# A routed attention-and-experts kernel: token numbers travel with the rows, and the expert stage scatters

**Profile.** One profiled execution on the slowest core, in us unless ns is written; L12 is line 12 of the kernel. 1 busy time (PEld: TensorE's weight loads), 2 busy tenths in 40 slices (PEclk: granted clock), 3 DMA queues, 4 the chain that ended last, 5 costly groups with the idle time before them and its releaser, 6 DMA issues.

```text
span 818.3 us, 13722 instructions
## 1 busy us (share of the span) xinstructions
PE 660.7 (81%) x3248; PEld 460.0 (56%) x3249; DVE 632.7 (77%) x1131; ACT 254.1 (31%) x584; POOL 472.7 (58%) x322
## 2 busy tenths in 40 slices
PE   4999989898898978889752059999999999387774
PEld 3787777677676757667641024444444445265554
DVE  1399999999999889999997526666666667367675
ACT  2013222232222313223112034444444444133431
POOL 3887779788887877897914412122122121577771
PEclk9899999999999989999975569999999999699998
DMA  7010121311213112131112723333333333678783
GB/s 231 1 65 26 33 91 51 110 47 59 97 52 111 39 46 103 45 115 46 39 39 95 277 72 129 130 126 129 128 134 122 129 134 122 182 224 250 242 259 104
DMA packets 57448, 90.67 MB, mean 111 GB/s; under 512 B 7902, under 2 KB 39646, under 8 KB 56383
## 3 DMA queue, kind: packets, MB, share of 16 engines
q1 hardware_dynamic: 44638, 60.31, 21.8%
q0 software_dynamic: 8256, 25.31, 9.9%
q10 hardware_dynamic: 4512, 4.60, 1.6%
HBM read 53.61 MB, written 36.57 MB: 110 GB/s over the span
## 4 chain that ended last, share of the span: by engine, by line
issue 31%; PE 29%; DVE 25%; POOL 10%; DMA 2%; ACT 1%; SPq 1%; DVEq 1%; POOLq 0%; ACTq 0%
DVE ps_o L990 13%; POOL sprod L816 6%; PE ps_kv L577 4%; PE ps_p L577 4%; PE ps_q L577 4%; PE ps_t L577 4%; PE ps_s L577 4%; PE ps_y L577 4%; PE ps_o L563 2%; PE ps_s L486 2%; POOL sprod L750 1%; DVE stats L898 1%; DVE res L881 1%; DVE smax L959 1%; DVE zsum L928 1%
## 5 line engine op out<-in xcount | busy, mean ns | idle before, releaser
L750 POOL TENSOR_TENSOR sprod<-qt,kv 128x4096 f32<-128x4096 f32 x32 | 229.0, 7159 | 63.6 <-ACT qt L646 44.7
L486 PE MATMUL ps_s<-sprod,eye 128*128 128x256 f32 x1024 | 232.4, 386 | 16.3 <-DVE sdiff L969 12.2
L486 PEld LDWEIGHTS ps_s<-sprod,eye 128*128 128x128 f32 x1024 | 195.0, 193 | 50.9 <-issue 18.8
L795 POOL TENSOR_TENSOR w_raw<-xrow,w_raw 128x256 bf16<-128x256 f32 x71 | 47.5, 669 | 179.5 <-ACT w_raw L696 179.5
L990 DVE TENSOR_REDUCE ps_o<-vprod 128x256 f32<-128x4096 f32 x32 | 141.3, 4417 | 0.0
L936 DVE TENSOR_TENSOR vprod<-ps_p,kv 128x4096 f32<-128x4096 f32 x32 | 141.3, 4415 | 0.0
L816 POOL DMA_INDIRECT sprod<-routed_g,pick x64 | 66.1, 1033 | 23.9 <-issue 15.6
L779 POOL DMA_INDIRECT routed_x<-x,posi x64 | 64.7, 1011 | 18.7 <-issue 14.9
L625 ACT COPY ot<-ps_t 128x256 f32<-128x256 f32 x32 | 11.9, 373 | 191.9 <-PE ps_t L505 148.5
L505 PE MATMUL ps_t<-xt,wdown 128*128 128x128 f32 x128 | 24.5, 319 | 37.4 <-DMA xt<-in_xT_dram 28.8
L1110 DVE SCALAR_TENSOR_TENSOR w_raw<-sprod,comb 128x512 f32<-128x512 f32 x32 | 23.9, 748 | 33.8 <-ACT sprod L710 33.8
(11 more groups left out here) (178 smaller groups left out, 1161.8 us busy)
## 6 DMA issues: line engine op xcount, KB each, us to landing
routed_g<-vprod SPq DMA_DIRECT2D x71, 256.0 KB, 2.1
xrow<-routed_x SPq DMA_DIRECT2D x71, 128.0 KB, 2.0
w_raw<-in_w_dram SPq DMA_DIRECT2D x8, 1024.0 KB, 4.8
xtok<-in_x_dram SPq DMA_DIRECT2D x32, 128.0 KB, 2.1
x_dram<-x SPq DMA_DIRECT2D x32, 128.0 KB, 1.7
sprod<-in_b_dram SPq DMA_DIRECT2D x8, 512.0 KB, 9.0
x<-x_dram SPq DMA_DIRECT2D x32, 128.0 KB, 3.5
out_dram<-vprod ACTq DMA_DIRECT2D x8, 512.0 KB, 4.3
```

The source lines that it names most:

```text
L486: mm = pe.matmul(ps_s[:, 0:HG], eye[:], sprod[:, b, k], start=(k == 0), stop=(k == DH - 1))
L750: pool.tensor_tensor(sprod[:, b].rearrange("p d (h g) -> p d h g", h=H), qr, kr, ALU.mult).then_inc(sprod_ready, 1)
L795: pool.tensor_tensor(xsplit[:, jb, 1], xrow[:, jb], xsplit[:, jb, 0], ALU.subtract).then_inc(x_lo_done, 1)
```

**Starting point.**

| what | value |
|---|---|
| median of three runs | 818.81 us (817.76 to 822.27) |
| the profiled execution | 820.14 us, span 818.3 us |
| TensorE matmul busy | 660.7 us (81%) |
| VectorE busy | 632.7 us (77%) |
| GpSimd busy | 472.7 us (58%) |
| ScalarE busy | 254.1 us (31%) |
| first stage, 40 to 400 us | VectorE busy 344.5 of 360 us |
| between the stages, 440 to 470 us | TensorE busy 3.6 of 30 us |
| expert stage, 520 to 660 us | TensorE busy 133.9 of 140 us, GpSimd 30.6 us |
| last stage, 720 to 790 us | TensorE busy 54.1, GpSimd 52.8, VectorE 51.1 of 70 us; DMA share 0.80, 243 GB/s |

**Computes.**

```python
q  = (x @ Wq + bq).reshape(B, T, H, Dh)              # H = 16, Dh = 16
kv = ((x @ Wdown + bdown) @ Wup + bup).reshape(B, T, H, 2 * Dh)
k, v = jnp.split(kv, 2, axis=-1)
att = softmax(jnp.einsum('bthd,btgd->bthg', rope(q), rope(k)) / sqrt(Dh))   # heads against heads of one token
x = layernorm(x + jnp.einsum('bthg,btgd->bthd', att, v).reshape(B, T, D) @ Wout + bout)

gate_scores = softmax(x @ Wg.T)                       # 8 experts
val, idx = top_k(gate_scores, 2); val = val / (val.sum(-1) + 1e-9)
for e in range(8):
    a, b = split(x @ W1[e].T + b1[e])                 # two halves of 512
    out += ((a * sigmoid(b)) @ Wo.T + bo) * comb[..., e]
x = layernorm(x + out)
```

**Modification.** Each routed row gets a 257th word that holds the number of its place in token order. The expert stage keeps it in `xrow` and uses it as the index of an indirect store from GpSimd, so `routed_g` lies in token order and the last stage reads it with plain loads on SyncE's queue. x1 stays in SBUF for all 32 tiles. The tails are padded with rows that carry spare numbers, by SyncE and ScalarE's queue, each one half of the experts. The block table is worked out on 128 partitions and spread by two matmuls. The output product becomes three bfloat16 passes, with `gt` and `wo` split in two halves. The final normalisation moves to ScalarE, the bias of the residual into the expert stage, and all hardware loops are unrolled.

```diff
-        routed_x = nc.dram_tensor("routed_x", (ROWS, D), F32, kind="Internal").ap()
-        x1_dram = nc.dram_tensor("x1_dram", (T, P, D), F32, kind="Internal").ap()
-        routed_g = nc.dram_tensor("routed_g", (NB * BR, HID), F32, kind="Internal").ap()
+        routed_x = nc.dram_tensor("routed_x", (ROWS, XW), F32, kind="Internal").ap()
+        routed_g = nc.dram_tensor("routed_g", (G_ROWS, HID), F32, kind="Internal").ap()
...
         def block_slots(eng, slot):
 
-            for m in range(2):
-                for j in range(3):
-                    slot(m, j, False)
-            with eng.Fori(2, NB // 3) as m:
-                for j in range(3):
-                    slot(m, j, True)
-            for m in range(NB // 3, NB // 3 + 2):
+            for m in range(NB // 3 + 2):
                 for j in range(3):
                     slot(m, j, False)
...
+        def pad_tails(eng, first):
+
+            eng.wait_ge(table_step, 1)
+            for e in range(first, E, 2):
+                end = eng.value_load(tab_end[0:1, e:e + 1], min_val=e * CAP, max_val=e * CAP + N)
+                eng.dma_start(routed_x[bass.ds(end, BR)], pad[:, e:e + XW]).then_inc(tails_padded, 16)
...
# SyncE, expert stage and last stage
-                    if past(3):
-                        sp.wait_ge(x_lo_done, b - 2)
+                    if past(6):
+                        g_out_done(sp, b - 6)
                     src = sp.value_load(tab_row[0:1, bass.ds(b, 1)], min_val=0, max_val=ROWS - BR)
-                    sp.dma_start(xrow[:, jb], routed_x[bass.ds(src, BR)]).then_inc(xrow_in[jb], 16)
-                b, jb, live, past = block_of(m, j, 4, steady)
-                if live:
-                    sp.wait_ge(g_ready, b + 1)
-                    sp.dma_start(routed_g.rearrange("(b p) n -> b p n", p=P)[b], grow[:, jb]).then_inc(g_out[jb], 16)
+                    sp.dma_start(xrow[:, b % 6], routed_x[bass.ds(src, BR)]).then_inc(xrow_in[b % 6], 16)
...
-                        sp.wait_ge(res3_ready, t - U + 1)
-                    sp.dma_start(x1[:, jt], x1_dram[t]).then_inc(xr_in[jt], 16)
+                        sp.wait_ge(mixed, t - U + 1)
+                    sp.dma_start(yg[:, jt], routed_g[0:N * TOPK].rearrange("(s t p) n -> t p s n", s=TOPK, p=P)[t]).then_inc(gathered[jt], 16)
...
# TensorE, last stage
-                    for c in range(CH):
-                        mm = pe.matmul(wo_bank[jt % 2][:, 0:D], gt[:, jt % 2, c * P:(c + 1) * P], wo[:, c],
-                                       start=(c == 0), stop=(c == CH - 1))
+                    n = 0
+                    for gg, w in ((gt_hi, wo_hi), (gt_lo, wo_hi), (gt_hi, wo_lo)):
+                        for c in range(CH):
+                            mm = pe.matmul(wo_bank[jt % 2][:, 0:D], gg[:, jt % 2, c * P:(c + 1) * P], w[:, c],
+                                           start=(n == 0), stop=(n == 3 * CH - 1))
+                            n += 1
...
# GpSimd, first stage: the second copy of a tile goes out after its number was changed
+            def send_second(t):
+
+                pool.wait_ge(sent[0][t % GT], 16 * (t // GT + 1))
+                pool.tensor_copy(x1[:, t, D:XW].bitcast(U32), ids[:, T + t:T + t + 1]).then_inc(id_set, 1)
+                pool.wait_ge(id_set, t + 3)
+                send(t, 1)
...
+                t = m * U + j - 11
+                if 0 <= t < T - GT:
+                    send_first(t)
+                if 0 <= t - 1 < T - GT:
+                    send_second(t - 1)
+                if t == T - GT:
+                    for t in range(T - GT, T):
+                        send_first(t)
+                    for t in range(T - GT, T):
+                        send_second(t)
...
# GpSimd, expert stage
             def block_slot(m, j, steady):
+
+                b, jb, live, past = block_of(m, j, 4, steady)
+                if live:
+                    pool.wait_ge(g_ready, b + 1)
+                    if past(4):
+                        g_out_done(pool, b - 4)
+                    after_waits(pool)
+                    pool.indirect_dma_start(
+                        routed_g, bass.IndirectOffsetOnAxis(ap=xrow[:, b % 6, D:XW].bitcast(U32), axis=0),
+                        grow[:, b % 4], None).then_inc(g_out[b % 4], 16)
 
                 b, jb, live, past = block_of(m, j, 1, steady)
                 if live:
                     pool.wait_ge(x_hi_done, b + 1)
                     if past(3):
                         pool.wait_ge(xrow_t, b - 2)
-                    pool.tensor_tensor(xsplit[:, jb, 1], xrow[:, jb], xsplit[:, jb, 0], ALU.subtract).then_inc(x_lo_done, 1)
+                    pool.tensor_tensor(xsplit[:, jb, 1], xrow[:, b % 6, 0:D], xsplit[:, jb, 0], ALU.subtract).then_inc(x_lo_done, 1)
...
# VectorE, expert stage
+                    if b % 2 == 1 and b // 2 < T:
+                        t = b // 2
+                        dve.scalar_tensor_tensor(out=x1[:, t, 0:D], in0=bo[:], scalar=csum[:, t:t + 1],
+                                                 in1=x1[:, t, 0:D], op0=ALU.mult, op1=ALU.add).then_inc(biased, 1)
```

More of the change, by code:

```diff
@@ L29 @@
 NC = D // P
+XW = D + 1
 H, DH = 16, 16
@@ L42 @@
 ZROW = E * CAP
-ROWS = ZROW + BR
+USED = N * TOPK // BR
+ROWS = ZROW + (NB - USED) * BR
+PADS = E + NB - USED
+G_ROWS = N * TOPK + PADS * BR
 LN_EPS, GATE_EPS = 1e-5, 1e-9
@@ L102, in postln_kernel @@
         comb = sb("comb", [P, T, TOPK])
[L103 to L106, removed]
+        x1 = sb("x1", [P, T, XW])
+        ids = sb("ids", [P, TOPK * T + PADS], U32)
         csum = sb("csum", [P, T])
@@ L160, in postln_kernel @@
         blocks_to = sb("blocks_to", [P, E])
[L161 to L167, removed]
+        room = sb("room", [P, E])
+        passed = sb("passed", [P, E])
+        moved = sb("moved", [P, E])
+        expert_raw = sb("expert_raw", [P, 1])
+        expert = sb("expert", [P, 1])
+        row = sb("row", [P, 1])
+        row_raw = sb("row_raw", [P, 1])
+        diag = sb("diag", [P, 2, P])
+        iota_p = sb("iota_p", [P, 1])
+        warm = sb("warm", [P, 1])
         tab_expert = sb("tab_expert", [P, NB], I32)
@@ L186, in postln_kernel @@
         mhalf3 = sb("mhalf3", [P, GT])
+        shift3 = sb("shift3", [P, 2, GT])
         rstd3 = sb("rstd3", [P, 2, GT])
@@ L253, in postln_kernel @@
         y_ready, ln_step = sem("y_ready"), sem("ln_step")
+        ids_in, id_set, sent = sem("ids_in"), sem("id_set"), [[sem(f"sent{s}{n}") for n in range(GT)] for s in range(TOPK)]
         rstd_ready, x1_ready = sem("rstd_ready"), sem("x1_ready")
         lat_ones, count_consts, consts_in = sem("lat_ones"), sem("count_consts"), sem("consts_in")
-        x1_stored = sem("x1_stored")
         lx_copied, lraw_ready = sem("lx_copied"), sem("lraw_ready")
@@ L262, in postln_kernel @@
         const_set = sem("const_set")
-        scattered = [sem(f"scattered{n}") for n in range(GT)]
-        pos_kept = sem("pos_kept")
         stored = [sem(f"stored{k}") for k in range(2)]
@@ L267, in postln_kernel @@
         w2_in = sem("w2_in")
-        table_step, zeros_set, tails_zeroed = sem("table_step"), sem("zeros_set"), sem("tails_zeroed")
+        table_step, pad_set, tails_padded = sem("table_step"), sem("pad_set"), sem("tails_padded")
         b1_in = sem("b1_in")
-        xrow_in = [sem(f"xrow_in{k}") for k in range(3)]
+        xrow_in = [sem(f"xrow_in{k}") for k in range(6)]
+        wo_in, wo_hi_done, wo_lo_done = sem("wo_in"), sem("wo_hi_done"), sem("wo_lo_done")
         x_hi_done, x_lo_done = sem("x_hi_done"), sem("x_lo_done")
         xrow_t, xt_copied, eye_b_set = sem("xrow_t"), sem("xt_copied"), sem("eye_b_set")
+        tab_mm = sem("tab_mm")
         hidden_ready, gate_biased, lin_biased = sem("hidden_ready"), sem("gate_biased"), sem("lin_biased")
         sig_ready, g_ready = sem("sig_ready"), sem("g_ready")
-        g_out = [sem(f"g_out{k}") for k in range(3)]
-        picked = sem("picked")
+        g_out = [sem(f"g_out{k}") for k in range(4)]
         gathered = [sem(f"gathered{n}") for n in range(U)]
-        xr_in = [sem(f"xr_in{n}") for n in range(U)]
         scaled, mixed, biased = sem("scaled"), sem("mixed"), sem("biased")
-        gt_ready, gt_copied, wo_ready = sem("gt_ready"), sem("gt_copied"), sem("wo_ready")
+        gt_ready, gt_hi_done, gt_lo_done, wo_ready = sem("gt_ready"), sem("gt_hi_done"), sem("gt_lo_done"), sem("wo_ready")
         res3_ready, stats_ready, mv_ready = sem("res3_ready"), sem("stats_ready"), sem("mv_ready")
+        bias_clear, shift3_ready = sem("bias_clear"), sem("shift3_ready")
         veps3_ready, rstd3_ready, out_ready = sem("veps3_ready"), sem("rstd3_ready"), sem("out_ready")
@@ L289, in postln_kernel @@
         CONST_LOADS = 8
-        LATE_LOADS = 3
-        TABLE = 25
+        LATE_LOADS = 2
+        TAB, TABLE = 17, 18
         hidden_bank = [(ps_q, ps_kv), (ps_s, ps_t), (ps_y, ps_p)]
@@ L302, in slots @@
         def slots(eng, slot):
-            for m in range(2):
```

(153 more changed lines are left out.)

124 lines of the change are left out of this document (42 added, 82 removed).

**Forecast.** The prediction took the expert stage as bound by TensorE at 3.06 us a block, lengthened to about 3.85 by GpSimd's store; 818.8 + 45 - 6 - 11 - 3 = 844, given as 842 us, range 806 to 862.

**Outcome.** Slower: a run takes 7.9% more time than it did.

The changed kernel took 885.23 us (median of four runs, 879.25 to 887.83) against 819.7 us before (817.76 to 822.27): a ratio of 1.0787, 95% interval 1.0722 to 1.0852. That is 8% slower, and past the upper end of the range that was given. The profiled execution took 879.25 us, with a span of 877.4; it is the shortest of the four, and the other three had a mean granted clock of 0.911 to 0.918 where it had 0.924.

What follows compares the result with a forecast made beforehand.

Steps and rivals of the forecast that it cites:

- the range that was given: Whole kernel: predicted time 842 us, range 806 to 862; slower 0.73, same 0.05, faster 0.22.
- the term of 53 us, cut to 45, for the expert stage: Expert stage: GpSimd's store ahead of the subtraction lengthens the block period from 3.06 to about 3.85 us, over 71 blocks.
- the 20 us of gains: Set against the expert stage's loss: 6 us between the stages, 11 in the last stage, 3 in the first.
- The start of an indirect transfer after a wait: Expert stage, GpSimd: about 0.33 us to start the indirect store once the product is there, before 0.97 us of transfer.
- the 8 us taken off for unrolled code: Expert stage: unrolled code shortens some gaps, so the loss is perhaps 45 us where the chain gave 53.
- the 3 that were forecast: First stage: stays bound by VectorE; fewer copies and no loop ends give 3 us.
- the 6: Between the stages: eight tail stores, split over two queues, finish under the scatters; less second-send copies, 6 us gained.
- a copy each: Between the stages: the second send of the last four tiles pays one copy each, counted within the 6 us gain.
- the 11: Last stage: without GpSimd's gathers the pace falls from about 3.15 to 2.8 us a tile, 32 x 0.35 = 11 us.
- The other side: Expert stage keeps 3.06 us a block, early hand-over or sooner product; only gains remain, 796 us; faster given 0.22.

**Why the prediction was right in direction and too small.**

**The main cause.** In the changed kernel GpSimd stores each block's product by an indirect DMA and only then subtracts the next block's low half, on which TensorE's transposes wait. The store waits for matmuls that have only just ended, so TensorE's next slot but one depends on its last one. With these two steps exchanged and nothing else changed the kernel took 801.5 us in place of 885.2, and 0.976 of the kernel before. With the store one slot later, still ahead of the subtraction, it took 800.9 us in one run. Put alone into the kernel before, the store made it take 925.9 us, where that kernel takes 820.8; about 70 us of this is the longer period at the full clock (71 x (4.05 - 3.07)), and the rest goes with a fall of TensorE's clock. The prediction named this mechanism from the order of the program.

**The step that was mis-sized: the term of 53 us, cut to 45, for the expert stage.** It measured 74 us. Three errors are in it; the first makes the term too large, the other two make it too small.

1. The chain was closed over one slot. The prediction ran from the transposes of a slot through product, store and subtraction to the transposes of the next, 3.85 us, and took that for the period, since "the loop closes on itself each block". But the product belongs to the matmuls that ended at about the time of those transposes; the chain from their end reaches the transposes of the second slot on, and it closes through TensorE's work in one slot. Twice the period is therefore the tail (end of matmuls to transposes two slots on) plus one slot of TensorE (start of its transposes to end of its matmuls). With the prediction's own figures and the trace of before that is (3.69 + 3.21) / 2 = 3.45 us: 3.69 is 565.01 less the end of the matmuls at 561.32, and 3.21 is TensorE's slot on the mean of 500 to 700 us. The loss would be 71 x (3.45 - 3.06) = 28 us, and the forecast, with the 20 us of gains, about 827 us. That the figure 3.85 lies near the measured 4.09 is luck. The prediction added that deeper buffers do not hide the chain; one slot more of lag, with one row buffer more, did (800.9 us). What shows the loop over two slots is the run in which the load of the expert's number was moved ahead: TensorE's slot fell by 0.73 us, the period by 0.40.
2. The start of an indirect transfer after a wait was taken as 0.33 us from a row that ended in "0.30 <-ACT x". That transfer followed another one at once (the one before ended at 443.57, and it started at 443.88); 0.30 us is the gap between two of them, and ScalarE's write, which ended at 443.55, had only come in about then. After a real wait the traces have 0.82 us: product ready at 602.90, transfer at 603.72. The same trace of before had it too: positions ready at 453.04, transfer at 453.87. This is most of what makes the tail 4.24 us (601.27 to 605.51, and the median of the stretch), worth 0.27 us a block.
3. TensorE's slot was taken as unchanged. On the mean of 500 to 700 us it became 3.74 us, from 3.21, worth 0.27 us a block. The sequencer loads the expert's number between transposes and matmuls. While TensorE has a backlog that is hidden in part or whole: before, the matmuls followed the transposes by 0.46 us on the mean, and in many slots by 0.22. In the changed kernel, where TensorE runs dry, it was 0.98. With the load ahead of the wait it was 0.27, and the kernel took 845.7 us.

Together (4.24 + 3.74) / 2 = 3.99 us; measured were 4.04 in the same stretch and 4.09 over the whole stage, at the end of which the clock fell; 71 x (4.09 - 3.07) = 72 of the 74 us.

Two slips in the working are smaller. The 53 us are 71 x 0.75, while 3.85 less 3.06 is 0.79, which gives 56. And the 8 us taken off for unrolled code did not come: at the full clock a block took 4.05 us with the store alone added and TensorE's loop still rolled, and 4.04 us in the changed kernel with all loops unrolled.

The Trainium skill, "Perfetto Trace Analysis", section "Sequencer Loop", says that sequencers push engine instructions into a queue and execute control instructions themselves. The traces agree: the register load showed least in the kernel before, where TensorE had work queued (0.22 to 0.74 us between transposes and matmuls), and most in the changed one, where it had not (0.67 to 1.17 us). That it can be done while the engine waits for data, if it stands ahead of that wait in the program, took 33 us off the span.

**The gains** were put at 20 us; the spans show 14.9.
- The first stage gained 7.8 us for the 3 that were forecast. The kernel before has one gap of 5.22 us on VectorE with no wait of the trace behind it, where its rolled loop begins the second round:

```profile
283.06 0.42 DVE L1012 TENSOR_TENSOR onorm<-ps_o,zinv 128x256 f32<-128x256 f32 x1
288.71 0.42 DVE L881 TENSOR_TENSOR res<-ps_y,xtok 128x256 f32<-128x256 f32 x1 [5.22 <-issue]
```

  With the store alone added, VectorE's loop still rolled, the gap was there too (4.89 us); the unrolled kernels have none. That unrolling alone removes it was not tried.
- Between the stages 0.8 us came of the 6. The tail stores did finish under the sends: from the end of the last send to the first matmul it took 9.5 us in place of 16.4. But the sends took 6.1 us more, counted from the last row positions (17.6 us in place of 11.5). The first four had to land before the first number was changed, and the second sends each took 2.02 us (457.60 to 459.62) in place of 1.26, as each waits for its copy: 0.20 us of copy and 0.84 us from it to the transfer. The price of "a copy each" left out the start after a wait, the same figure as in point 2.
- The last stage gained 6.3 us of the 11. The pace before was put at 3.15 us a tile and measures 3.05 (VectorE's mixing, first to last tile); after, it is 2.86 where 2.8 was forecast: 31 x 0.19 = 6 us. Most of what is missing is thus the pace of before, which had been put too slow. Without the gathers VectorE stood idle for 19.5 us waiting for ScalarE's scaling, which in every fourth slot stands behind 2.07 us of normalisation that the change moved there. What that costs was not tried.

**The other side** that was named, an indirect instruction that hands over early or a product that is ready sooner, so that the stage keeps its 3.06 us a block and 796 us remain, did not come: the product was no sooner (1.63 us after the end of its matmuls, 1.62 in the figures of before) and the instruction held GpSimd for 0.98 us. The time near it, 801.5 us, is what the exchanged order gives.

**What to carry to other kernels.**

- A step put into an in-order engine's slot is priced by its wait, not its length: find what it waits for, how many slots old that is, and who waits for what stands behind it. If a chain from the end of a slot's work comes back n slots later, the period is (tail + one slot's own work) / n, unless the engine's own pace is slower. Here one slot more of lag, or the other order, took 84 us off with the same instructions.
- An estimate of such a loop has to use the costs of an engine that has run dry (the start after a wait, a register load on the sequencer), not those of the same lines while work is queued.
- A releaser named in a row is the one whose end came last, not the cause. Before a start-up time is read from it, look for a row in which nothing else ran on that engine.

**What the runs showed of the hardware that was not expected.**

- An indirect DMA of GpSimd starts 0.82 us after the product that it waits for, 0.30 us after another one, and holds the engine for 0.98 us (128 rows of 2 KB).
- Moving one register load of TensorE's sequencer ahead of a wait shortened TensorE's slot by 0.73 us on the mean, more than the 0.52 us by which the gap between transposes and matmuls had grown over the kernel before (0.46 to 0.98 us).
- With like gaps in TensorE's work the clock stayed full in one kernel and fell in another. The changed kernel kept 1.00 from 480 to 720 us at about 4.04 us a block, with single waits of up to 1.3 us; with the register load moved ahead it kept 1.00 from 500 to 700 us with waits of up to 1.5 us, in about every second slot. With the store alone put into the kernel before, with waits of up to 1.6 us, it was 0.86 on the mean, and the period 4.69 us, from 500 to 700 us, and 1.00 with 4.05 us from 725 to 790 us. In its low stretches the clock was at the lower of the two levels (1.2 of 2.4 GHz), four matmuls in 1.91 us for 1.03. Why it recovered at about 720 us stays open. At the end of the changed kernel's expert stage it fell as well (0.84 from 740 to 760 us, 4.62 us a block from 727 us on), which is a few microseconds of the 74.
- Exchanging two steps of one engine moved the time by 84 us, while 70 us more of that engine's busy time in the stage cost nothing in the good order: blocks came every 3.03 us, as fast as with no store on it at all.
